# Unmasked sixteen-head attention: four weighing groups in one block behind the last scores

## What was changed

Only the plan of the unmasked attentions changes, in two entries: the first weighing group moves from slot 8, the second stays at slot 23, the third and fourth move from slot 27 to 23, and the turning of the maxima moves from slot 28 to 24. Slots 24 to 30 hold no other TensorE work in this plan. The other engines' slots, the products and the buffers are the same.

```diff
     False: Plan(turned=[0, 2, 4, 6, 8, 10, 12, 14, 16, 18, 20, 22], shift=[0, 2, 4, 6, 8, 10, 12, 14, 16, 18, 20, 22],
-                scores=[0, 0, 2, 4, 6, 8, 8, 11, 12, 14, 16, 17, 18, 18, 20, 22], weigh=[8, 23, 27, 27], keys=[0, 2],
+                scores=[0, 0, 2, 4, 6, 8, 8, 11, 12, 14, 16, 17, 18, 18, 20, 22], weigh=[23, 23, 23, 23], keys=[0, 2],
                 low=[2, 4], rows=0, q=3, values=[16, 20, 31], turn=7, divide=8, back=12, out=18, update=18,
-                stats=[18, 23, 24], maxima=28, pv=2, split=26, split_low=22, norm=25, xnT=0, q_out=3, k_out=[0, 2],
+                stats=[18, 23, 24], maxima=24, pv=2, split=26, split_low=22, norm=25, xnT=0, q_out=3, k_out=[0, 2],
                 v_out=[16, 20, 31], oT=14, m_out=26),
```

## The computation

```python
def _L2_xattn_ref(v, k, q, wq, bq, wk, bk, wv, bv, wo, bo):
    qh = _split_heads(q @ wq + bq, B)
    kh = _split_heads(k @ wk + bk, B)
    vh = _split_heads(v @ wv + bv, B)
    logits = jnp.einsum('bhqd,bhkd->bhqk', qh, kh) / jnp.sqrt(jnp.float32(DEPTH))
    weights = jax.nn.softmax(logits, axis=-1)
    attn = jnp.einsum('bhqk,bhkd->bhqd', weights, vh)
    concat = attn.transpose(0, 2, 1, 3).reshape(B, S, D_MODEL)
    return concat @ wo + bo
...
    x = x + jnp.tanh(g_xattn[2]) * _L2_xattn_ref(ctx_1024, ctx_1024, _layernorm(x, axis=-1), ...)
```

## Baseline

| | |
|---|---|
| time, median of 3 runs | 1407.85 us (1407.03 to 1411.52) |
| span of the profiled execution, first to last instruction | 1407.5 us |
| mean granted TensorE clock in it | 0.970 |
| PE (matmul) busy | 1309.7 us, 93% |
| PEld (weight load) busy | 977.1 us, 69% |
| DVE (VectorE) busy | 1105.5 us, 79% |
| ACT (ScalarE) busy | 693.9 us, 49% |
| POOL (GpSimd) busy | 415.0 us, 29% |
| PE busy in 180 to 240 us (layer 0), of 60 us | 59.29 us, DVE 47.64, ACT 42.41 |
| PE busy in 840 to 900 us (layer 2), of 60 us | 59.21 us, DVE 43.68, ACT 41.17 |

### Profiler output for the unedited kernel

The page is one execution under the profiler, slowest core; times in us unless marked ns, Lnnn a source line. Parts: engine busy times, 40 slices in busy tenths (PEclk is TensorE's granted clock), DMA queues, the critical chain, the costliest instruction groups (busy, mean ns, idle before and its releaser), DMA issues. The chain is left out here.

```text
span 1407.5 us, 36465 instructions
## 1 busy us (share of the span) xinstructions
PE 1309.7 (93%) x11864; PEld 977.1 (69%) x11864; DVE 1105.5 (79%) x3711; ACT 693.9 (49%) x1639; POOL 415.0 (29%) x580
## 2 busy tenths in 40 slices
PE   5999999899899999999799889999988998997998
PEld 3777888645467777776545568878867887885766
DVE  7798778678779998888678867767665886668997
ACT  2666677544345555555333356766762323332322
POOL 2332346444433344446134423432420000000000
PEclk8999999999989999999899999999999998999999
DMA  5544455231333333334011233333347351550000
GB/s 170 158 121 117 138 147 147 82 113 49 85 98 99 94 85 93 90 88 128 16 53 50 77 106 106 86 96 102 87 132 205 124 172 45 140 148 25 16 15 23
DMA packets 134073, 138.11 MB, mean 98 GB/s; under 512 B 38601, under 2 KB 121292, under 8 KB 133836
## 3 DMA queue, kind: packets, MB, share of 16 engines
q1 hardware_dynamic: 133948, 136.51, 33.8%
HBM read 100.98 MB, written 35.48 MB: 97 GB/s over the span
## 5 line engine op out<-in xcount | busy, mean ns | idle before, releaser
L1143 DVE TENSOR_REDUCE negm<-ps 112x1 f32<-112x375 f32 x512 | 260.3, 542 | 107.4 <-PE ps L1267 105.6
L1267 PE MATMUL ps<-kst,qst 96*112 96x375 f16 x768 | 232.5, 338 | 13.9 <-DVE negm L1143 8.1
L853 ACT ACTIVATE p<-ps 125x448 f32<-125x448 f32 x336 | 177.3, 543 | 109.3 <-PE ps L1295 72.0
L1282 PE MATMUL ps<-qst,kst 112*125 112x224 f16 (+1 forms) x1152 | 209.9, 264 | 8.2 <-POOL qst L822 4.3
L822 POOL TENSOR_TENSOR qst<-m_row,diag 16x448 f16<-16x448 f16 x128 | 130.2, 1046 | 280.1 <-ACT m_row L932 274.5
L1282 PEld LDWEIGHTS ps<-qst,kst 112*125 112x125 f16 (+1 forms) x1152 | 146.6, 138 | 43.4 <-issue 9.5
L1773 PE MATMUL ps<-fw,xs_e 128*128 128x512 f16 x672 | 162.4, 385 | 0.0
L1127 DVE TENSOR_SCALAR ps<-ps 125x448 f32<-125x448 f32 x192 | 120.1, 629 | 31.1 <-PE ps L1282 31.0
L1139 DVE CUSTOM_DVE_ANT_0 with_mask<-ps,mask_add 112x375 f16<-112x375 f32 x256 | 134.3, 545 | 11.5 <-issue 10.1
L1267 PEld LDWEIGHTS ps<-kst,qst 96*112 96x112 f16 x768 | 97.2, 131 | 46.6 <-DVE negm L1143 20.7
L1190 PE MATMUL ps<-wkv_split,ctxT 128*125 128x256 f16 x864 | 121.6, 278 | 1.1 <-DVE ks L1098 1.1
(11 more groups left out here) (262 smaller groups left out, 2507.2 us busy)
## 6 DMA issues: line engine op xcount, KB each, us to landing
k_split<-ks SPq DMA_DIRECT2D x48, 375.0 KB, 3.5
kst<-k_split SPq DMA_DIRECT2D x96, 187.5 KB, 2.9
fw<-in_w SPq DMA_DIRECT2D x16, 1024.0 KB, 7.2
qst<-q_split SPq DMA_DIRECT2D x96, 112.0 KB, 2.4
kst<-k_split SPq DMA_DIRECT2D x96, 93.8 KB, 2.7
stage<-in_ctxT SPq DMA_DIRECT2D x16, 375.0 KB, 3.9
ctxn<-in_ctx SPq DMA_DIRECT2D x16, 375.0 KB
rows<-x SPq DMA_DIRECT2D x48, 112.9 KB, 2.5
```

The source lines that it names most:

```text
L853: act.activation(p[p_of[hg]][kt], ps[0:KR, BK_ST + n % 2, 0:4 * S], ACT.Exp).then_inc(s_exp, 1)
L1143: dve.tensor_reduce(g.negm[1 - par][:, h:h + 1], scored, AX_X, ALU.max, negate=True).then_inc(s_max, 1)
L1267: mm = pe.matmul(ps[0:S, BK_S + h % 2, 0:SK], g.q_stack[q][0:96, h, :], g.k_stack[q][0:96, h // 2, :], start=True, stop=True)
L1282: mm = pe.matmul(bank[:, 2 * r * S:2 * (r + 1) * S], g.k_stack[par][0:rows, pr, kt * KR:(kt + 1) * KR], g.q_stack[par][0:rows, 2 * pr:2 * ...
```

## Timing with the edit

The edit cost 0.92% of the run time.

The changed kernel takes 1421.47 us (median of 4 runs, 1419.03 to 1426.24) against 1407.44 us of the kernel before in the same series: ratio 1.0092, 95% interval 1.0071 to 1.0114. It is slower by about 14 us; the forecast was 1424 us.

The account below looks back on a forecast made before the run. The prediction took TensorE to issue back to back in the unmasked attentions, except waiting for VectorE's division in mid-batch. Nothing gained there, 28 to 30 times 0.57 us paid at the end: 1407.85 + 16.5, about 1424 us, likely 1413 to 1429.

Parts of the forecast that it names:

- the new slot at which TensorE turns the maxima: Unmasked attentions, behind the last scores: moving the maxima from slot 28 to 24 changes nothing, no other TensorE work before it.
- the group's old place, in the middle of a batch: Slot 8: removing the 0.72 us group makes TensorE wait 0.7 us longer for VectorE's division, so nothing is gained.
- The 46 waits and 18.7 us: TensorE before turning back the divided heads: a wait for the division at nearly every batch, 46 times, 18.7 us in all.
- each batch pays the full group behind the last scores: End of each batch, where TensorE has no wait: the moved group is new work, about 0.57 us longer per batch.
- The sum: Two unmasked attentions of 16 batches, some 14 or 15 each complete: 28 to 30 times 0.57, 16 to 17 us.
- The strongest way to the other side: Middle of the batch: division not binding, TensorE uses the time; 0.15 us saved 30 times, 1403 us; chance of faster 0.06.

## Looking back

### Why the prediction was right

The main cause: the change takes one weighing group (p times v for four heads), 0.57 to 0.72 us of TensorE, out of a stretch in which TensorE waits for VectorE, and puts it into a stretch in which VectorE waits for TensorE. Next to nothing is won in the first, and the group is paid in the second: in layer 2 a batch grew from 14.97 to 15.54 us, by 0.57, and VectorE's idle time behind the block from 2.57 to 3.15 us, by 0.58. The same cut at both places shows it: with two thirds of the group left out at its old place, the time was 0.9982 of the kernel before and the batch of layer 2 14.96 us; with them left out in the block, the ratio fell from 1.0092 to 1.0039 and the batch by 0.38 us, which is the length that was cut.

The prediction's steps one by one:

- That the new slot at which TensorE turns the maxima does nothing, as no TensorE work lies between the old slot and the new one. This was not run alone, but the traces bear it out: the turn starts 0.69 us behind the start of the last group in both kernels, and what hangs on it, TensorE's waits for the maxima that GpSimd spreads, came to 4.3 us in the whole run before and after (the matmuls of L1282). With only the group moved, to right behind the point where TensorE turns back the divided heads, and the maxima left where they were, the kernel was slower by 1.88%.
- That the group's old place, in the middle of a batch, gives nothing back: right, and shown by the cut. The reason was given too narrowly. The prediction had TensorE wait 0.7 us longer for the division, at the turning back. Measured in layer 2 were two waits, 0.28 us at a score whose bank VectorE still read and 0.50 us at the turning back, where 0.15 had stood. With the turning back put two slots later the second wait vanished from the matmuls and a batch still took 15.42 us. What binds is VectorE's whole sequence there, and the division is a part of it. The 46 waits and 18.7 us that the prediction read as one at nearly every batch are 31 of weight loads and 15 of matmuls; the matmuls idled 5.6 us, and in layer 0 they did not idle there at all but for the last batch.
- That each batch pays the full group behind the last scores, since TensorE has no wait there: right in layer 2, where 14 batches grew by 0.56 us each. In layer 0 it missed: 11 batches grew by 0.30 us each. TensorE had waits in these batches that the prediction put at nothing: in six of the 11 up to 0.28 us behind the block, for the keys' context by the reading of the rows, and in two a single wait, of 0.43 us for a maximum and of 0.40 us for a DMA. After the change these are gone; that the longer block covers them is argued and was not isolated. The price of a batch in layer 0 is thus the term that was mis-sized, 0.57 us for 0.30.
- The sum, 28 to 30 times 0.57, 16.5 us, where about 14 were measured: this is nearer than its terms deserve, and in part luck. Between the two profiled executions (13.6 us) the 25 batches above make 11.1 us, 7.9 in layer 2 and 3.3 in layer 0. The first and last steps of the two attentions add 6.9 us, part of it at a lower clock, and the stretch between them, nearly all of it untouched by the change, took 4.6 us less, 3.9 of them where the granted clock was higher.
- The strongest way to the other side, that TensorE would use the time freed in the middle and gain 0.15 us a batch from the shorter cost of a group inside a run of groups, was ruled out by the same cut: 0.4 us less work in the middle left the batch of layer 2 at 14.96 us.

The profile before had shown TensorE busy for 59.21 us of 60 in layer 2, which looks like an engine without waits. The Trainium skill ("Perfetto Trace Analysis", section "Identifying the Most-Contended Engine") says that the busy share of matmuls is not a good measure of how close TensorE is to its roofline, because pipelined instructions look smaller in the trace. In this case the share misled as to what the work was worth: at 59.21 us of 60, 0.4 us of matmuls left out in the middle shortened a batch by 0.01 us. The same page (section "Optimization Strategy") says that where the most-contended engine changes over time, interleaving the regimes can help. The change does the reverse: it separates what had been interleaved, and a batch of layer 2 pays 0.57 us for it.

### What to carry to other kernels

A piece of work that stands in front of a wait can be free, whatever its engine's busy share says, and costs its length wherever that engine is the one the others wait for: here the same 0.4 us of matmuls were worth 0.01 us of a batch at one place and 0.38 at the other. Before regrouping work in an engine's order, read at both places which engine idles: in layer 2, 0.15 us of TensorE's idle time at one place and 2.57 us of VectorE's at the other told the outcome. Do so in every stretch that the change reaches: in layer 0, where TensorE had short waits of its own, a batch paid 0.30 us and not 0.57. When a wait is moved away and a batch takes almost as long (15.42 us against 15.54), the binding thing is the sequence of the engine behind it.

### What the runs showed of the hardware that was not expected

A part of the kernel that the change doesn't touch moved by about 4 us, with TensorE's clock. From the last turning back of layer 0 to the first of layer 1 it took 149.69 us before, 145.83 after the change, 146.39 with two thirds of the group left out at its old place, 149.71 with them left out in the block, 145.89 with the group right behind the turning back and 150.11 with the turning back later, in one profiled execution each: two levels, in no order with the edits. The granted clock (the column behind POOL's count) in the 44.2 us up to that row, before and after:

```profile
384.00:428.20 44.20, 39.89 (x336) 26.44 (x336) 34.52 (x156) 18.42 (x42) 17.88 (x29) 0.88 0.35 96
```

```profile
387.50:431.70 44.20, 39.17 (x345) 25.39 (x346) 35.58 (x162) 19.16 (x44) 20.14 (x34) 0.96 0.40 110
```

In the last step of layer 2 the clock went the other way, before and after:

```profile
1046.00:1057.00 11.00, 8.23 (x133) 6.02 (x133) 5.43 (x25) 6.52 (x15) 1.77 (x2) 1.00 0.01 1
```

```profile
1057.00:1070.00 13.00, 10.56 (x131) 8.32 (x131) 5.42 (x25) 5.90 (x13) 1.17 (x2) 0.74 0.01 3
```

There the last two turnings back lie 7.46 us apart before and 10.24 after. These 2.78 us are no part of the 0.57 a batch, and not all of them are the clock's: in the last step of layer 0, with a granted clock of 1.00 in both, the same distance grew from 7.46 to 8.74 us. A mean below 1 is a mixture of 2.4 and 1.2 GHz, and in both stretches TensorE has gaps (matmul busy before: 39.89 us of 44.20 and 8.23 of 11.00). That is why the cause was read from the batches at full clock, and not from the difference of the totals.
